# Normalising on ScalarE in one stage, POOL's bias product behind the router, and unread matrix products in both routers of a two-layer decoder

## The chip, the cores and the metric

The kernel runs on one core of a Trainium2 chip. A core has TensorE (PE, matrix products, with its weight load PEld), VectorE (DVE), ScalarE (ACT), GpSimd (POOL) and SyncE (SP, which issues most transfers). Each has its own instruction queue and works it off in order; semaphores tie them together. The metric is the device time of one execution in microseconds; lower is better. The kernel before took 1095.07 us in the median of three runs.

## The reference, cut to what matters

Sixteen sequences of 128 tokens with 128 features pass through two decoder layers. Each layer adds, to the residual `x`, a self-attention, a cross-attention and a mixture of experts, each on the normalised tokens:

```python
def _layernorm(x, axis=-1, eps=1e-05):
    m = jnp.mean(x, axis=axis, keepdims=True)
    v = jnp.var(x, axis=axis, keepdims=True)
    return (x - m) / jnp.sqrt(v + eps)

x = x + attn0(_layernorm(x))                 # 16 heads of 64
x = x + xattn0(_layernorm(x), ctx, mask)     # 16 heads of 8, 120 keys, mask, biases
x = x + ffn0(_layernorm(x))                  # 8 experts, each takes its best 512 tokens, gelu
x = x + attn1(_layernorm(x))
x = x + xattn1(ctx, _layernorm(x))           # one head of 128
x = x + ffn1(_layernorm(x))                  # 16 experts in 4 groups, top 4 per token, and a shared one

# ffn0's router and bias
scores = softmax(xt @ Wr); G, idx = top_k(scores.T, 512)
X_e = gelu(X_in @ W1 + b1) @ W2 + b2         # b2 enters weighted with the gate G
```

## The kernel before, in words

The residual `m.X` stays in SBUF, one batch of 128 tokens by 128 features in 128 columns. The stages run one after the other, and in each the loop goes over the 16 batches (`for_batches`: two written out, a loop of two per turn, two written out). Each engine has its own function per stage (`cross0_tensor`, `cross0_scalar`, `cross0_vector`, `cross0_pool`, ...), so the order on an engine is the order in which that function issues; semaphores (`s["xn_ready"]` and so on) are counters that the other engines wait on.

**Normalising.** After a stage has added its output to a batch of `m.X`, DVE takes that batch's statistics. `moments_vector` turns those of batches 0 to 11 (part 0) and 12 to 15 (part 1) into mean and variance, and POOL's `moments_pool` (L232) raises the variance to the power -1/2, `m.rstd`. `normalise` (L239) then makes the normalised tokens of one batch on DVE, in a `scalar_tensor_tensor` with `rstd` spread over 128 columns as its second tensor. It waits for `rstd_ready` at batches 0 and 3. All six stages call it. PE transposes the result (`L343`, `L762`, `L1087`, `L1222` by stage) and ACT copies the transposed tokens out of PSUM.

**First cross-attention.** A batch is worked in four slots u of four heads. PE adds the mask by a product with the identity (L775), then the scores in three products (L80 to L82), transposes the exponentials of two slots earlier (L785) and multiplies the values (L795). DVE takes the maxima of each slot (L936), copies transposed probabilities (L942), and in slot 1 normalises the tokens of batch b + 2 (`tokens`, L239), in slot 2 makes the low part of the query (`low_q`, L950). ACT makes the exponentials (L863), and in slot 2 rounds a piece of W1 for the experts (L923). POOL, in `cross0_pool`, multiplies the high and the low part of the keys with the mask of heads (L1011, 128x1920 each) for a coming batch, and subtracts the rounded piece of W1 (L163). It begins them when ACT's piece is there (`split_hi`).

**Routers.** `router_tensor`, `router_scalar` and `router_vector` serve both layers. Per batch: tokens (L239), transposition (L1222), two copies by ACT (L1243, L1244), the low part by DVE (L1263), the product with the router's weights (L1230, 8 or 16 columns), and its copy (L1273). Then layer 0 goes to `route0_vector`: a softmax (L1311 to L1316), and a threshold for each expert, found bit by bit, in which each count is summed over partitions by a small product on PE (L1414); PE does the first experts' products (L80 to L82 and L1399) between. Twelve of these need no count, and the transposed score comes after six of them (L1427). Layer 1 goes to `route1_vector`, a chain of some 60 small DVE operations.

**POOL in layer 0's expert stage.** `route0_pool` spreads the bias b2 over the batches (L1363, 128x2048), and `split_attention1_pool` splits the value weights of the next attention in two casts (L159) and two subtractions (L163). Both stand in POOL's queue behind the moments of this stage and ahead of those of the next.

## Time and profile before

| | us |
|---|---|
| timed runs | 1097.09, 1078.03, 1095.07 (median 1095.07) |
| the profiled execution | 1080.3, of which 1078.4 are the span |
| first attention | 0 to 266 |
| first cross-attention | 266 to 423 |
| first router | 429 to 450 |
| threshold, experts of layer 0 | 450 to 671 |
| second attention | 671 to 903 |
| second cross-attention | 903 to 942 |
| second router and routing | 943 to 975 |
| experts of layer 1 | to 1078 |

The span is the time from the first to the last instruction. Stages overlap by some microseconds; the borders are those at which PE goes over. The mean granted clock of TensorE is 0.96 of its full speed. A busy share of PE of nine tenths or more is reached in most slices of the span; where it is not, another engine's instruction or the clock decides.

### The profile page before, as it was taken

The numbers are of one execution on the slowest core, as the hardware profiler recorded it, in microseconds if no ns is written. First come the engines' busy times: TensorE is split into PE (matmuls) and PEld (weight loads), VectorE is DVE, ScalarE is ACT, GpSimd is POOL, SyncE is SP. The second block draws the span as 40 slices with busy tenths as digits, with TensorE's granted clock in tenths as the row PEclk, the third lists the DMA queues.
The fourth block names the chain that finished last, engine by engine and source line by source line (L and its number), as shares of the span: only waits on it lengthen the run. The fifth ranks groups of instructions, "written<-read, shape, count | busy, mean of one in ns | idle before, by whom it ended". The sixth has DMA issues, their size and how long they took to land.

```text
span 1078.4 us, 28451 instructions
## 1 busy us (share of the span) xinstructions
PE 995.9 (92%) x10050; PEld 846.4 (78%) x10050; DVE 645.1 (60%) x1682; ACT 570.9 (53%) x2310; POOL 323.2 (30%) x231
## 2 busy tenths in 40 slices
PE   4999999998888898799999998899999998977998
PEld 3888888875666665599899998788888886756997
DVE  4777777776788887655611122566666666665433
ACT  2655656542777777444444443566555554543443
POOL 1323323236677784300000000232232236102332
PEclk9999999999899999599999999999999998958999
DMA  5222222233200000000000000000000001000000
GB/s 217 78 81 64 73 78 78 78 121 123 79 1 0 0 0 1 1 1 1 1 2 1 1 1 1 1 2 0 0 0 0 0 1 67 1 0 1 10 10 20
DMA packets 40031, 32.16 MB, mean 30 GB/s; under 512 B 34450, under 2 KB 35748, under 8 KB 39332
## 3 DMA queue, kind: packets, MB, share of 16 engines
q1 hardware_dynamic: 39364, 27.49, 8.1%
q0 software_dynamic: 608, 3.88, 1.0%
q8 instruction: 39, 0.64, 0.3%
q14 instruction: 20, 0.16, 0.0%
HBM read 21.92 MB, written 9.44 MB: 29 GB/s over the span
## 4 chain that ended last, share of the span: by engine, by line
PE 84%; DVE 6%; ACT 4%; issue 3%; POOL 1%; DMA 0%; DVEq 0%; ACTq 0%; SPq 0%; POOLq 0%
PE PJ L1399 11%; PE S L392 6%; PE PJ L372 6%; PE TP L404 6%; PE PJ L378 6%; PE MX L435 5%; PE S L80 3%; PE S L82 3%; PE S L81 3%; PE OV L1634 3%; PE OV L426 3%; PE OV L423 3%; PE PJ L80 2%; PE TP L80 2%; PE TP L81 2%
## 5 line engine op out<-in xcount | busy, mean ns | idle before, releaser
L500 ACT ACTIVATE arena<-S,small 128x128 f32<-128x128 f32 x512 | 180.9, 379 | 83.1 <-DVE small L586 83.1
L695 POOL TENSOR_TENSOR arena<-arena,small 128x512 f32<-128x512 f32 x128 | 133.1, 1040 | 304.6 <-DVE small L592 304.6
L1399 PEld LDWEIGHTS PJ<-W,arena 128*128 128x128 f32 x1024 | 122.7, 192 | 5.0 <-ACT arena L1466 0.3
L1399 PE MATMUL PJ<-W,arena 128*128 128x128 f32 x1024 | 123.2, 275 | 0.0
L586 DVE TENSOR_REDUCE small<-S 128x4 f32<-128x512 f32 x128 | 82.5, 686 | 56.8 <-PE S L392 56.8
L500 ACT ACTIVATION_READ_ACCUMULATOR arena<-S,small 128x1 f32 x512 | 111.9, 219 | 0.0
L232 POOL TENSOR_TENSOR rstd<-st,consts 128x12 f32<-128x12 f32 (+1 forms) x12 | 19.8, 1651 | 300.4 <-DVE st L224 300.4
L863 ACT ACTIVATE arena<-S,small 128x120 f32<-128x120 f32 x256 | 89.6, 377 | 35.0 <-DVE small L936 25.1
L1497 DVE SCALAR_TENSOR_TENSOR X<-PJ,arena,X 128x128 f32 (+1 forms) x96 | 27.0, 344 | 111.1 <-PE PJ L1399 111.1
L1466 ACT ACTIVATE arena<-S,b1T 128x512 f32<-128x512 f32 x64 | 43.8, 689 | 92.6 <-PE S L82 92.3
L522 ACT ACTIVATE arena<-PJ 128x512 f32<-128x512 f32 x64 | 38.3, 598 | 92.9 <-PE PJ L82 92.8
L598 DVE COPY arena<-TP 128x512 f32<-128x512 f32 x128 | 86.9, 679 | 0.2 <-PE TP L404 0.2
L392 PEld LDWEIGHTS S<-arena 64*128 64x128 f32 x1024 | 62.2, 187 | 23.6 <-issue 23.6
L392 PE MATMUL S<-arena 64*128 64x128 f32 x1024 | 74.4, 285 | 0.3 <-DVE arena L581 0.2
L372 PE MATMUL PJ<-XTs,wqkv 128*64 128x64 f32 x2048 | 72.1, 228 | 1.9 <-ACT arena L512 1.2
L372 PEld LDWEIGHTS PJ<-XTs,wqkv 128*64 128x64 f32 x2048 | 65.7, 142 | 8.6 <-issue 3.4
L404 PE MATMUL TP<-consts,arena 128*128 128x128 f32 x512 | 70.1, 280 | 0.2 <-POOL arena L695 0.2
L378 PE MATMUL PJ<-XTs,wqkv 128*128 128x128 f32 x512 | 68.3, 283 | 2.2 <-ACT arena L512 1.6
L239 DVE SCALAR_TENSOR_TENSOR xn<-X,mean,rstd 128x128 f32 (+1 forms) x80 | 65.2, 820 | 3.6 <-POOL rstd L232 3.6
L378 PEld LDWEIGHTS PJ<-XTs,wqkv 128*128 128x128 f32 x512 | 62.4, 196 | 5.8 <-ACT arena L512 4.8
L1011 POOL TENSOR_TENSOR Kblk_parts<-KT0hi,consts 128x1920 fp32r<-128x1920 f32 x16 | 54.3, 3396 | 38.2 <-ACT W1hi L923 35.8
L435 PE MATMUL MX<-w_o,arena 128*128 128x128 f32 x512 | 62.5, 275 | 0.8 <-DVE arena L607 0.8
(278 smaller groups left out, 2249.7 us busy)
## 6 DMA issues: line engine op xcount, KB each, us to landing
v_scratch<-arena SPq DMA_DIRECT2D x16, 512.0 KB, 2.6
arena<-v_scratch SPq DMA_DIRECT2D x16, 512.0 KB, 4.2
W<-in_W SPq DMA_DIRECT2D x2, 2048.0 KB, 10.4
wqkv<-in_wqkv POOLq DMA_DIRECT2D x1, 1536.0 KB, 6.8
W<-in_w13T POOLq DMA_DIRECT2D x1, 1152.0 KB, 5.9
X<-in_x SPq DMA_DIRECT2D x1, 1024.0 KB, 4.9
out<-X SPq DMA_DIRECT2D x4, 256.0 KB, 2.2
ctxT<-in_ctxT SPq DMA_DIRECT2D x1, 960.0 KB, 10.1
```

Source lines behind the costliest of these rows:

```text
L80: pe.matmul(out, lhsT[1], rhs[0], start=start, stop=False)
L372: ins = pe.matmul(bank[half * 64:half * 64 + 64, c * 64:c * 64 + 64], w[:, (2 * c + g) * 64:(2 * c + g) * 64 + 64], t.xT[p][:, half * 64:h ...
L378: ins = pe.matmul(bank[:, c * T:(c + 1) * T], w[:, chunk * 128:(chunk + 1) * 128], t.xT[p], start=True, stop=True)
L392: ins = pe.matmul(m.S[half][:, j * 128:(j + 1) * 128], t.Q[p][rows, pair], t.K[p][rows, pair], start=True, stop=True)
L404: ins = pe.transpose(m.TP[half][:, j * 128:(j + 1) * 128], t.P[u][:, j * 128:(j + 1) * 128], m.ident)
L435: ins = pe.matmul(m.MX[:, 0:D], t.OT[p][:, c * T:(c + 1) * T], m.w["w_o"][:, c * D:(c + 1) * D], start=(c == 0), stop=(c == 7))
L500: ins = act.activation(t.P[u][:, j * 128:(j + 1) * 128], m.S[u % 2][:, j * 128:(j + 1) * 128], ACT.Exp, bias=t.negmax[u][:, j:j + 1], accu ...
L586: v.tensor_reduce(t.negmax[u], m.S[u % 2][:, :].rearrange("p (j k) -> p j k", j=HU), AX.X, ALU.max, negate=True).then_inc(s["negmax_ready" ...
L598: v.tensor_copy(t.PT[u], m.TP[u % 2][:, :]).then_inc(s["probsT_ready"], 1)
L695: po.tensor_tensor(P, P, t.inverse[u].unsqueeze(2).to_broadcast([128, HU, 128]), ALU.mult)\
L863: ins = act.activation(t.P[u][:, j * KL:(j + 1) * KL], m.S[u % 2][:, j * KL:(j + 1) * KL], ACT.Exp, bias=t.negmax[u][:, j:j + 1], accum_ou ...
L1399: ins = pe.matmul(m.PJ[e % 2][:, i * D:(i + 1) * D], H[:, c * GT + i * T:c * GT + (i + 1) * T], m.w["W2"][:, (e * C0 + c) * D:(e * C0 + c ...
```

## The change

1. `cross0_vector` no longer normalises. DVE makes, in `cross0_shift_vector`, the vector -mean * rstd for all batches of a part (into `m.st1`), and ACT makes the tokens in `cross0_tokens_scalar`, as an activation Identity with `rstd` as scale and that vector as bias: two ahead of the loop, then batch b + 2 in slot 1 behind the query's two activations.
2. `normalise` is a `tensor_scalar` with `mean` and `rstd` as two scalars per partition, in the other five stages.
3. `route0_pool` waits for the last logits instead of `stream_ready`.
4. `router_tensor` issues, behind each batch's product, one product of 512 columns into each of the two banks `m.TP`: identity times the first 512 columns of the mask in bf16. Nothing reads them.

```diff
--- before.py
+++ after.py
@@ -236,8 +236,8 @@
 
     if isinstance(b, int) and b in (0, 3):
         v.wait_ge(m.rstd_ready, 2 * k + 1 + b // 3)
-    return v.scalar_tensor_tensor(dst, m.X[:, bass.ds(b * D, D)], m.mean[:, bass.ds(b, 1)],
-                                  m.rstd[:, bass.ds(b, 1)].to_broadcast([128, D]), ALU.subtract, ALU.mult)
+    return v.tensor_scalar(dst, m.X[:, bass.ds(b * D, D)], m.mean[:, bass.ds(b, 1)], m.rstd[:, bass.ds(b, 1)],
+                           ALU.subtract, ALU.mult)
 
 
 
@@ -727,7 +727,7 @@
 
 
 
-CR_SEMS = ["xn_ready", "xT_in_psum", "xT_ready", "q_proj", "q_high", "q_ready", "kblk_ready", "vblk_ready",
+CR_SEMS = ["shift_ready", "xn_ready", "xT_in_psum", "xT_ready", "q_proj", "q_high", "q_ready", "kblk_ready", "vblk_ready",
            "scores_ready", "negmax_ready", "exp_done", "probsT_in_psum", "probsT_ready", "av_done",
            "inv_done", "inv_ready", "invT_in_psum", "invT_ready", "oT_ready", "out_done", "res_done"]
 
@@ -850,6 +850,22 @@
     return bass.ds(b * (E0 * F0 // B), E0 * F0 // B)
 
 
+def cross0_shift_vector(v, m, part):
+    cols = part_columns(part)
+    v.wait_ge(m.rstd_ready, 3 + part)
+    v.scalar_tensor_tensor(m.st1[:, cols], m.mean[:, cols], -1.0, m.rstd[:, cols], ALU.mult, ALU.mult)\
+        .then_inc(m.cr["shift_ready"], 1)
+
+
+def cross0_tokens_scalar(act, m, b, p):
+    s, t = m.cr, cr_tiles(m)
+    if isinstance(b, int) and b in (0, 3):
+        act.wait_ge(s["shift_ready"], 1 + b // 3)
+    need(act, s["xT_in_psum"], b - 1)
+    act.activation(t.xn[p], m.X[:, bass.ds(b * D, D)], ACT.Identity, bias=m.st1[:, bass.ds(b, 1)],
+                   scale=m.rstd[:, bass.ds(b, 1)]).then_inc(s["xn_ready"], 1)
+
+
 def cross0_scalar(act, m):
     s, t = m.cr, cr_tiles(m)
 
@@ -897,6 +913,8 @@
 
     loaded(act, m, "x0")
     act.preload_act_table(ACT.Exp)
+    cross0_tokens_scalar(act, m, 0, 0)
+    cross0_tokens_scalar(act, m, 1, 1)
     take_xT(0)
     act.wait_ge(m.bias_scaled, 1)
     take_q(0, 0)
@@ -915,6 +933,8 @@
                 take_inverse(b - 1)
             if u == 1 and not known_last(b):
                 take_q(b + 1, 1 - p)
+            if u == 1 and not (isinstance(b, int) and b + 2 >= B):
+                cross0_tokens_scalar(act, m, b + 2, p)
             if u == 3 and not known_last(b):
                 place_values(b + 1, 1 - p)
             if u == 2:
@@ -941,10 +961,6 @@
         need(v, s["av_done"], n - 1)
         v.tensor_copy(t.PT[u % 2][0:KL, :], m.TP[u % 2][0:KL, :]).then_inc(s["probsT_ready"], 1)
 
-    def tokens(b, p):
-        need(v, s["xT_in_psum"], b - 1)
-        normalise(v, m, 1, b, t.xn[p]).then_inc(s["xn_ready"], 1)
-
     def low_q(b, p):
         v.wait_ge(s["q_high"], b + 1)
         v.tensor_tensor(t.qT[p][1], t.q[p], t.qT[p][0], ALU.subtract).then_inc(s["q_ready"], 1)
@@ -970,8 +986,7 @@
 
     loaded(v, m, "x0")
     scale_bias(v, m, "x0bq", XHD)
-    tokens(0, 0)
-    tokens(1, 1)
+    cross0_shift_vector(v, m, 0)
     low_q(0, 0)
 
     def slots(b, p):
@@ -984,8 +999,8 @@
                 take_probsT(n - 2, (u - 2) % U)
             if u == 1 and not known_first(b):
                 inverses(b - 1, 1 - p)
-            if u == 1 and not (isinstance(b, int) and b + 2 >= B):
-                tokens(b + 2, p)
+            if u == 1 and known_first(b):
+                cross0_shift_vector(v, m, 1)
             if u == 2 and not known_last(b):
                 low_q(b + 1, 1 - p)
             if u == 1 and known_last(b):
@@ -1228,6 +1243,8 @@
         pe.wait_ge(s["xT_ready"], k + 1)
         need(pe, s["logits_ready"], k - 1)
         pe.matmul(t.L[p][:, 0:E], t.xT[p], w[:, :], start=True, stop=True).then_inc(s["logits_done"], 1)
+        for bank in m.TP:
+            pe.matmul(bank[:, :], m.identb[:, :], m.maskb[:, 0:512], start=True, stop=True)
 
     transpose_tokens(0, 0)
     for_batches(pe, slots)
@@ -1358,7 +1375,7 @@
 def route0_pool(po, m):
 
     t = r0_tiles(m)
-    po.wait_ge(m.stream_ready, 3)
+    po.wait_ge(m.rt["logits_ready"], B)
     loaded(po, m, "ffn0")
     po.tensor_tensor(t.b2sel.rearrange("p (b d) -> p b d", b=B), m.w["b2rep"][:, :].unsqueeze(1).to_broadcast([128, B, D]),
                      m.headmask.unsqueeze(2).to_broadcast([128, B, D]), ALU.mult).then_inc(m.r0["b2_ready"], 1)
```

On ACT, in slots 1 and 2 of the cross-attention's loop, the token activation stands as follows. The names are `xn` for normalised tokens, `st` and `rstd` for bias and scale; line 863 of before is 879 here.

```order
L897 ACTIVATE arena<-small 128x4x4x8
L891 ACTIVATE arena<-PJ,x0bq 128x128
L892 ACTIVATE q_parts<-PJ,x0bq 128x128
L41 REGISTER_ALU
L865 ISA
L865 ACTIVATE xn<-X,st,rstd 128x128
L874 REGISTER_ALU
L41 REGISTER_ALU
L879 ACTIVATE arena,small<-S,small 128x120 x4
L904 ACTIVATE arena<-MX 128x128
L943 ISA
L943 ACTIVATE W1hi<-W 128x256
```

Before, the exponentials of slot 2 (here L879 in the row behind `xn`) followed the query's second activation directly.

On DVE, in the same loop, before the change (`q_parts` is the low query, `small` the maxima and sums):

```order
L936 TENSOR_REDUCE small<-S 128x4
L41 REGISTER_ALU
L942 COPY arena<-TP 120x512
L955 RECIPROCAL small<-small 128x16
L41 REGISTER_ALU
L239 ISA
L239 REGISTER_ALU
L239 SCALAR_TENSOR_TENSOR xn<-X,mean,rstd 128x128
L935 REGISTER_ALU
L936 TENSOR_REDUCE small<-S 128x4
L942 COPY arena<-TP 120x512
L950 TENSOR_TENSOR q_parts<-arena,q_parts 128x128
```

and now:

```order
L956 TENSOR_REDUCE small<-S 128x4
L41 REGISTER_ALU
L962 COPY arena<-TP 120x512
L971 RECIPROCAL small<-small 128x16
L955 REGISTER_ALU
L956 TENSOR_REDUCE small<-S 128x4
L962 COPY arena<-TP 120x512
L965 REGISTER_ALU
L966 TENSOR_TENSOR q_parts<-arena,q_parts 128x128
```

The normalising instruction between the reciprocal and the maxima of slot 2 is gone; nothing else changed its place.

On PE, in the routers, the loop's two batches are now (`MX` and `PJ` take the transposed tokens, `OV` and `PJ` the logits):

```order
L1237 MATMUL PJ<-consts,xn 128x128
L1243 REGISTER_ALU
L41 REGISTER_ALU
L1245 MATMUL OV<-Wr,XTs 128x8
L1247 MATMUL TP<-maskb,identb 128x512 x2
L1235 REGISTER_ALU
L1237 MATMUL MX<-consts,xn 128x128
L1245 MATMUL PJ<-Wr,XTs 128x8
L1247 MATMUL TP<-maskb,identb 128x512 x2
```

The rows L1247 are new, and each transposition behind them now follows two products of 512 columns.

On POOL the order is the same as before; only the wait of the bias product (L1363, now L1380) is another. The four splits of wv behind it, two casts and two subtractions, wait for it in POOL's queue and so move in time with it.

## Rows read from the trace of the kernel before

**Rows 1.** the page: busy time of each engine, share, instructions.
```profile
PE 995.9 (92%) x10050; PEld 846.4 (78%) x10050; DVE 645.1 (60%) x1682; ACT 570.9 (53%) x2310; POOL 323.2 (30%) x231
```

**Rows 2.** busy by stretch: length, PE, PEld, DVE, ACT, POOL, clock, DMA, GB/s.
```profile
26.00:232.00 206.00, 203.77 (x3807) 179.60 (x3807) 147.08 (x290) 122.78 (x564) 61.47 (x60) 1.00 0.26 75
...
266.00:423.00 157.00, 137.66 (x1115) 98.03 (x1115) 127.49 (x230) 118.94 (x663) 109.54 (x47) 0.97 0.04 14
...
432.00:455.00 23.00, 16.07 (x52) 12.46 (x53) 15.84 (x55) 8.76 (x30) 7.91 (x6) 0.50 0.00 1
...
942.00:960.00 18.00, 13.26 (x48) 10.17 (x47) 11.60 (x54) 6.58 (x30) 1.24 (x2) 0.50 0.00 0
```

**Rows 3.** L239 in the cross-attention: ns min/median/max, first and last start.
```profile
L239 DVE SCALAR_TENSOR_TENSOR xn<-X,mean,rstd x13: 2181/2357/2589, 284.1 to 401.8; 128x128 f32 x12, 128x128 f32<-128x128 f32 x1
```

**Rows 4.** timeline, cross-attention pass: start, length, engine, line, [idle before].
```profile
352.81 2.35 DVE L239 SCALAR_TENSOR_TENSOR xn<-X,mean,rstd 128x128 f32 x1
...
351.62 3.40 POOL L1011 TENSOR_TENSOR Kblk_parts<-KT0lo,consts 128x1920 fp32r<-128x1920 f32 x1
```

**Rows 5.** PE alone, a pass without the held instruction: length, busy, clock, DMA.
```profile
408.98:417.17 8.19, 8.19 (x73) 1.00 0.01 2
```

**Rows 6.** timeline of PE, a pass with it; one chain piece.
```profile
395.56 0.43 PE L795 MATMUL OV<-arena 120*32 120x128 f32 x8 [0.53 <-DVE arena L942]
...
396.64 0.37 PE L775 MATMUL S<-maskb,identb 128*128 x1 [0.65 <-ACT arena L863]
...
359.28 0.26 PE PJ L762
```

**Rows 7.** timeline of the pass without it: ACT, PE and DVE.
```profile
412.79 0.39 ACT L863 ACTIVATE arena<-S,small 128x120 f32<-128x120 f32 x1
...
414.15 0.31 ACT L888 ACTIVATE arena<-MX 128x128 f32<-128x128 f32 x1
...
414.69 0.38 PE L775 MATMUL S<-maskb,identb 128*128 128x480 bf16 x1
...
413.27 0.29 DVE L950 TENSOR_TENSOR q_parts<-arena,q_parts 128x128 fp32r<-128x128 f32 x1
```

**Rows 8.** timeline at the cross-attention's start, DVE and PE.
```profile
265.86 2.06 DVE L239 SCALAR_TENSOR_TENSOR xn<-X,mean,rstd 128x128 f32<-128x128 f32 x2
...
267.80 0.30 PE L762 MATMUL PJ<-consts,xn 128*128 128x128 f32 x1 [2.56 <-DVE xn L239]
```

**Rows 9.** timeline in the first router: DVE and POOL.
```profile
432.69 3.60 DVE L239 SCALAR_TENSOR_TENSOR xn<-X,mean,rstd 128x128 f32<-128x128 f32 x1 [1.01 <-POOL rstd L232]
...
432.55 3.60 POOL L1363 TENSOR_TENSOR arena<-b2rep,consts 128x2048 f32<-128x2048 f32 x1
...
438.87 1.35 DVE L239 SCALAR_TENSOR_TENSOR xn<-X,mean,rstd 128x128 f32 x1
...
438.81 1.26 POOL L163 TENSOR_TENSOR wv_lo<-wqkv,wv_hi 128x512 fp32r<-128x512 f32 x1
```

**Rows 10.** one line of PE in the first router's and second router's loop.
```profile
L1222 PE MATMUL MX<-consts,xn x4: 474/474/475, 442.2 to 448.1; 128*128 128x128 f32 x4
...
L1222 PE MATMUL MX<-consts,xn x5: 473/475/475, 950.4 to 958.5; 128*128 128x128 f32 x5
```

**Rows 11.** chain of waits (start, length): 512-column products around 456 us.
```profile
451.49 0.43 PE S L81
...
456.75 0.23 PE S L81
```

**Rows 12.** timeline behind the first router's last product, DVE and PE.
```profile
450.98 0.29 DVE L1312 TENSOR_TENSOR arena<-arena,small 128x128 f32<-128x128 f32 x1
...
452.26 0.29 DVE L1316 TENSOR_TENSOR arena<-arena,small 128x128 f32<-128x128 f32 x1
...
456.13 0.28 PE L1414 MATMUL MX<-small,consts 128*128 128x1 f32 x2
```

**Rows 13.** timeline of PE in the second router, its one long wait.
```profile
947.42 0.47 PE L1222 MATMUL PJ<-consts,xn 128*128 128x128 f32 x1 [1.68 <-DVE xn L239]
```

## The prediction, made before the kernel ran

> **What bounds the kernel now.** I read the page first, then the busy time by stretch, then one instruction's source view, then timelines. On the page TensorE (PE) is busy 92% of the span [rows 1], so an edit pays only where PE stands still or runs at its low clock. By stretch [rows 2] the first attention is PE's own (203.77 of 206.00 us): whatever VectorE (DVE) saves there is hidden. Slack lies in three places that the change touches: the first cross-attention (137.66 of 157.00 us), the first router (16.07 of 23.00, clock 0.50) and the second (13.26 of 18.00, clock 0.50).
>
> In the cross-attention line L239, the normalising instruction, ran 13 times at 2357 ns in the median between 284.1 and 401.8 us [rows 3]: a pitch of (401.8 - 284.1) / 12 = 9.8 us. The timeline says why it is slow: at 352.81 it waits inside its own duration for POOL's key block, 351.62 plus 3.40 us, and ends at 355.16, 0.14 us behind it [rows 4]. What DVE has queued behind it are the maxima, so PE then stands twice in a pass, 0.53 us for copied probabilities and 0.65 us for ACT's exponentials [rows 6]. The pass from 408.98 to 417.17 us has no L239 (no tokens are left to normalise): PE is busy for all of its 8.19 us [rows 5]. That pass is also without the token transposition, 0.26 us in the chain [rows 6]. So PE's own floor for a full pass is 8.19 + 0.26 = 8.45 us.
>
> **Part 1: tokens of the cross-attention go to ScalarE (ACT).** L239 leaves DVE; ACT gets one activation a batch. Its price by the nearest ACT rows: four exponentials with their four accumulator reads took 414.15 - 412.79 = 1.36 us, 0.34 each pair [rows 7]; I take 0.3. Its cover: in that pass PE's product that needs those exponentials started at 414.69, 0.54 us behind 414.15, and PE never waited [rows 5, 7]. So 0.3 fits into 0.54. POOL's key blocks stay; what could be held next is low_q, the subtraction L950 with two SBUF inputs, which started unheld at 413.27 [rows 7]. In the faster pass it comes some 0.5 us ahead of a block's end, by my count of one pass (the split of W1 follows exponentials of slot 2, the two blocks take 6.8 us); DVE reached its next maxima with about that much idle time, so I charge nothing. Gain: 13 x (9.8 - 8.45) = 17.6 us, which is also the upper bound, since PE's work stays. Lower bound: if the 0.3 of ACT and a hold of low_q both come through with 0.3 each, 13 x 0.75 = 9.8 us. I take 17.6, since the pass without L239 has every other instruction.
> At the start [rows 8] the first L239 is held until POOL's block ends (267.5), PE starts at 267.80. The new small product of mean and rstd on DVE (two SBUF inputs, 128x12) would be held as long, and ACT's activation comes behind it: +0.4 us. If the small one is not held, -1.2.
>
> **Part 2: the shorter normalise in the other stages.** No row shows the tensor_scalar form on 128x128 from SBUF to SBUF; bounds are nothing and half of the unheld 0.35 us of today. First and second attention: zero, PE is full. The pipeline of the second cross-attention has 16 of them, so between 0 and -2.8 us; I take -0.5, since most are beside PE's work there. In the routers PE gets longer (part 4), so nothing.
> The Trainium skill says, in "VectorE: DVE Perf Modes", section on Mode 2x_2P, that a one-source fp32 instruction in SBUF streams through both read ports at two elements a cycle. No row of this case shows it; by that rate, an estimate from the page, it would save some 0.07 us per instruction and leave the sum within 0.5 us.
>
> **Part 3: POOL's bias product waits for the last logits.** Today it lies on one L239 of the router: 3.60 us instead of 0.35, and the split of wv behind it holds another for 1.35 [rows 9]. Both holds go: -3.25 - 1.0 = -4.25 us. But POOL's four splits are queued behind the bias product and move with it. The new place is the stretch where DVE makes the softmax and the threshold's first counts. L1312 and L1316, both tensor_tensor with two SBUF inputs, start at 450.98 and 452.26 unheld [rows 12]. POOL will start its 3.60 us about 0.35 before L1312's turn: held 3.25. L1316 then meets the first cast and subtraction (1.26 us [rows 9]): held another 0.8, and the first threshold operation may meet the second subtraction, 0.8 again. From there to the first count's product I reckon 1.9 us (transposition, copy, compare, sum). First threshold product: 450.98 + 3.25 + 1.28 + 0.8 + 1.9 + 0.8 = 459.0 instead of 456.13: +2.9 us, with PE meanwhile idle, since it has only twelve 512-column products that do not need the threshold and only six ahead of the score.
> That a plain tensor_tensor is held is not shown by any row: L239 is the only one caught. The Trainium skill, "SBUF — State Buffer", section "SBUF: two separate sides", says that a DVE instruction with two SBUF inputs and a GpSimd instruction exclude each other for their whole length; the held L239, 0.14 us behind POOL's end, agrees. By that rule the place of the stall moves; without it the opening costs nothing and gains PE's clock, below.
>
> **Part 4: two unread products of 512 columns per batch in both routers.** Price of one: 0.43 us at the low clock, 0.23 at the full one [rows 11]. PE has today a batch in 5.9 / 6 = 0.98 us in the first router and 8.1 / 8 = 1.01 in the second [rows 10], nearly all of it PE's work at clock 0.50. At 0.50 a batch becomes 0.98 + 0.86 = 1.84 us. At the full clock PE's old part halves to about 0.55, plus 0.46: 1.01. So the filler costs 0.86 a batch until the clock rises and nothing behind. In the trace the clock rose at about 456 us, some 5 us after PE had become dense at 450.7 [rows 2, 11]. The first two batches' fillers fall into the wait for the second part of rstd (1.01 us [rows 9], 1.68 on PE [rows 13]); I count three more batches at the low clock, 3 x 0.87 = 2.6 us, and eleven at 0.04: 3.0 us per router. In the first router the twelve products behind it then run at 0.23 instead of 0.43, a gain that the wait for the score (part 3) eats; in the second the serial routing on DVE follows, so the 3.0 stay.
>
> **Sum**, against the profiled execution, 1080.3 us: -17.6 + 0.4 - 0.5 (cross-attentions) - 4.25 + 3.0 + 2.9 (first router) + 3.0 (second) = -13.0, so **1067 us**. Of the three timed runs one (1078.03) lies where the profiled one does, two lie 17 us above, so the median of 1095.07 is not what this sum starts from.
>
> **Rivals.**
> A. The forecast, with the stall gone from the cross-attention and the routers slightly dearer: 1067 us. Chance 0.38.
> B. The stall comes back in the cross-attention at low_q or as ACT's turn, at the lower bound: 1067 + 7.8 = 1075 us. For it: POOL is busy 7.6 us of every pass. Against: DVE idled ahead of several maxima in the pass without L239. Chance 0.14.
> C. The upper level of the timed runs is the same hold, worse: 17 us over 13 passes is 1.3 us a pass. Then it goes with L239, and the median falls from 1095 to 1067, 2.6%. For it: the size fits, and nothing else in the profile waits in so even a pattern. Against: the profile shows only the lower level. Chance 0.20.
> D. A plain tensor_tensor is not held. Then part 3 costs nothing (-2.9), the twelve products behind the router keep their 12 x 0.20 = 2.4 us, and the start gives 1.6: 1060 us. This is against the page on SBUF. Chance 0.10.
> E. Slower. The clock does not rise in the routers, since PE still waits in every batch for ACT. Then 14 batches in each pay 0.86: 24 us instead of 6.0, and the idle time in part 3 starts the experts at the low clock for another 5 us: 1067 + 18 + 5 = 1090 us, 0.9% slower than the profiled one. It turns the sign once the routers together cost 19 us instead of 6. For it: both routers stand at 0.50 throughout. Against: PE at that clock would have 1.84 us of work a batch and nothing to wait for. Chance 0.10.
> F. As A, but the upper level stays and holds the median: 1067 + 16 = 1083 us. Chance 0.08.
>
> **Range and chances.** 1056 to 1084 us takes in A, B, C, D and F with an uncertainty of some 4 us each and leaves E out. A measurement of this kernel tells about 2% from no change. Faster by over 2%: all of C, a quarter of A, half of D: 0.35. Slower by over 2%: the tail of E, 0.03. Within 2%: 0.62.
>
> **What the next profile would show.** Right: L239's successor on ACT near 0.3 us, thirteen passes at 8.4 to 8.6 us, PE's two idle rows gone; no 3.60 us instruction on DVE in the router, but L1312's successor at over 3 us and PE idle for some 4 us ahead of the score's transposition; the routers' clock at 0.50 for their first third and then 1.00, at a pitch near 1.0 us. Wrong: passes above 8.9 us with a held low_q (B), the routing's tensor_tensor at 0.29 us (D), a pitch of 1.8 us at clock 0.50 to the end (E). The number fails most easily where ACT has less than 0.3 us to spare, since that counts 13 times.

## The result, and the profile after

| | us |
|---|---|
| changed kernel, four runs | 1062.8, 1063.53, 1083.7, 1083.28 |
| kernel before, four runs | 1097.09, 1078.03, 1095.07, 1078.5 |
| ratio at the lower level of each | 0.9854, interval 0.9837 to 0.9871 |
| profiled: time and span | 1062.8 and 1061.0 (before 1080.3 and 1078.4) |

The kernel became 1.5% faster: more than its noise, and less than the 2% that the forecast set as the border of "no change". Both kernels come out at two levels, 17 to 21 us apart; "at the lower level" below is the median of the runs there, and ratios to the kernel before use those runs alone. The forecast was -13.0 us against the profiled execution, measured were -17.5.

The first row of the page, busy time by engine (us, share of the span, instructions), which answers [rows 1]:

```profile
PE 998.2 (94%) x10114; PEld 841.6 (79%) x10114; DVE 617.1 (58%) x1668; ACT 576.3 (54%) x2326; POOL 323.5 (30%) x231
```

By stretch, columns as in [rows 2] (the granted clock is the third number from the end):

```profile
26.00:232.00 206.00, 204.21 (x3808) 179.72 (x3808) 146.68 (x291) 122.56 (x561) 62.03 (x60) 1.00 0.26 75
288.00:396.00 108.00, 106.42 (x899) 76.24 (x892) 79.37 (x163) 96.96 (x537) 94.15 (x38) 1.00 0.00 0
417.00:420.00 3.00, 2.87 (x11) 1.91 (x12) 1.59 (x8) 0.89 (x4) 0.00 (x0) 0.50 0.03 5
420.00:423.00 3.00, 3.00 (x14) 2.06 (x13) 1.74 (x9) 0.89 (x4) 0.00 (x0) 0.50 0.00 0
425.00:431.00 6.00, 5.93 (x35) 3.26 (x35) 4.39 (x21) 3.10 (x14) 0.00 (x0) 1.00 0.00 0
437.00:441.00 4.00, 3.63 (x11) 2.94 (x12) 2.44 (x11) 2.64 (x4) 2.06 (x3) 0.58 0.00 0
```

The first attention is PE's as before. In the first cross-attention (288 to 396) PE now works 106.42 of 108 us. The router (413 to 431) is at the low clock until 423.8 us and at the full one behind that.

The tokens' new instruction, by its line (count, duration ns as minimum/median/maximum, first and last start), and low_q, which took over as the held one:

```profile
L865 ACT ACTIVATE xn<-X,st,rstd x16: 478/517/519, 267.6 to 388.3; 128x128 f32 x12, 128x128 f32<-128x128 f32 x4
L966 DVE TENSOR_TENSOR q_parts<-arena,q_parts x16: 282/460/1176, 270.1 to 397.4; 128x128 fp32r<-128x128 f32 x16
```

The timelines of DVE, POOL and PE (start, duration, engine, line, operation; in brackets idle time and its releaser), at the start of the cross-attention and behind the router:

```profile
264.14 3.40 POOL L1026 TENSOR_TENSOR Kblk_parts<-KT0lo,consts 128x1920 fp32r<-128x1920 f32 x1
265.89 1.67 DVE L856 SCALAR_TENSOR_TENSOR st<-mean,rstd 128x12 f32<-128x12 f32 x1
268.23 0.30 PE L762 MATMUL PJ<-consts,xn 128*128 128x128 f32 x1 [2.97 <-ACT xn L865]
...
431.60 3.61 POOL L1380 TENSOR_TENSOR arena<-b2rep,consts 128x2048 f32<-128x2048 f32 x1 [15.05 <-DVE arena L1290]
431.87 3.48 DVE L1329 TENSOR_TENSOR arena<-arena,small 128x128 f32<-128x128 f32 x1
435.90 1.26 POOL L163 TENSOR_TENSOR wv_lo<-wqkv,wv_hi 128x512 fp32r<-128x512 f32 x1
436.33 0.97 DVE L1333 TENSOR_TENSOR arena<-arena,small 128x128 f32<-128x128 f32 x1
437.37 0.33 PE L1444 MATMUL MX<-consts,arena 128*128 128x128 f32 x1 [4.12 <-DVE arena L1333]
```

These are the pictures that were forecast: the small product L856 ends at 267.56, as POOL's block does (267.54), L1329 ends at 435.35, 0.14 us behind POOL's bias product, and PE idles 4.12 us ahead of the score's transposition. The other two long instructions on DVE there are L1333 (0.97 us, beside a subtraction of POOL's splits) and L1341 (0.87 us instead of 0.16, beside the next one).

Stage lengths read from the same starts of PE in each trace (first product of one stage to that of the next; the first experts' stretch runs from the router's first transposition to the second attention's):

| us | before | changed | tokens_only | bias_early | no_filler | bias_sliced | best |
|---|---|---|---|---|---|---|---|
| first cross-attention | 161.4 | 145.1 | 145.0 | 146.6 | 146.7 | 146.5 | 144.1 |
| router 0 and experts | 243.6 | 243.7 | 242.4 | 241.0 | 243.4 | 237.6 | 238.5 |
| second attention | 231.5 | 231.2 | 232.5 | 231.4 | 232.6 | 231.4 | 232.5 |
| second cross-attention | 39.2 | 37.6 | 38.3 | 57.0 | 57.0 | 57.0 | 37.0 |
| router 1 to the experts' output product | 43.4 | 43.5 | 42.8 | 43.7 | 43.2 | 43.5 | 43.5 |

The 57.0 us in the fourth row of bias_early, no_filler and bias_sliced are where the upper level lies (experiments 6, 10 and 12); their other rows are comparable. The first row has 145 us in two traces and 146.5 to 146.7 in three, all with the same code in that stage: the difference is TensorE's clock at its start (below, at part 1).

### The profile page after: what moved, and what is told of

The parts are those of the page before. It is cut to its first block, busy times and chain, and to the rows that moved or that the text cites. A ratio compares the mean times of both kernels' runs of the same rounds, so it can differ in the third digit from the quotient of the medians.

```text
span 1061.0 us, 28581 instructions
## 1 busy us (share of the span) xinstructions
PE 998.2 (94%) x10114; PEld 841.6 (79%) x10114; DVE 617.1 (58%) x1668; ACT 576.3 (54%) x2326; POOL 323.5 (30%) x231
## 4 chain that ended last, share of the span: by engine, by line
PE 87%; DVE 5%; ACT 4%; issue 2%; POOL 1%; DMA 0%; ACTq 0%; SPq 0%; DVEq 0%; POOLq 0%
PE PJ L1416 11%; PE S L392 6%; PE PJ L372 6%; PE TP L404 6%; PE PJ L378 6%; PE MX L435 5%; PE S L80 3%; PE S L82 3%; PE S L81 3%; PE OV L1651 3%; PE OV L426 3%; PE OV L423 3%; PE PJ L80 3%; PE TP L80 2%; PE TP L82 2%; PE TP L81 2%
## 5 line engine op out<-in xcount | busy, mean ns | idle before, releaser
L500 ACT ACTIVATION_READ_ACCUMULATOR arena<-S,small 128x1 f32 x512 | 111.9, 219 | 0.0
L879 ACT ACTIVATE arena<-S,small 128x120 f32<-128x120 f32 x256 | 91.0, 400 | 15.0 <-DVE small L956 14.8
L1483 ACT ACTIVATE arena<-S,b1T 128x512 f32<-128x512 f32 x64 | 43.7, 690 | 92.8 <-PE S L82 92.6
L522 ACT ACTIVATE arena<-PJ 128x512 f32<-128x512 f32 x64 | 38.3, 598 | 92.6 <-PE PJ L82 92.6
L879 ACT ACTIVATION_READ_ACCUMULATOR arena<-S,small 128x1 f32 x256 | 62.9, 246 | 0.0
L404 PEld LDWEIGHTS TP<-consts,arena 128*128 128x128 f32 x512 | 55.6, 142 | 8.4 <-POOL arena L695 0.5
## 6 DMA issues: line engine op xcount, KB each, us to landing
W<-in_W SPq DMA_DIRECT2D x2, 2048.0 KB, 10.5
```

Source lines behind the costliest of these rows:

```text
L404: ins = pe.transpose(m.TP[half][:, j * 128:(j + 1) * 128], t.P[u][:, j * 128:(j + 1) * 128], m.ident)
L500: ins = act.activation(t.P[u][:, j * 128:(j + 1) * 128], m.S[u % 2][:, j * 128:(j + 1) * 128], ACT.Exp, bias=t.negmax[u][:, j:j + 1], accu ...
L879: ins = act.activation(t.P[u][:, j * KL:(j + 1) * KL], m.S[u % 2][:, j * KL:(j + 1) * KL], ACT.Exp, bias=t.negmax[u][:, j:j + 1], accum_ou ...
```

## The experiments

**1. tokens_only.** The kernel before with part 1 alone (the first cross-attention's hunks of the diff above, nothing else).

> The kernel before with part 1 alone: the cross-attention's tokens on ACT, the old normalise form, POOL's bias product at its old place, no unread products. Theory (part 1 carries the change): passes of the first cross-attention at 8.6 to 8.7 us as in the changed kernel, its last product 15.9 us earlier than before, everything behind it as before: 1080.3 - 15.9 = 1064.4 us, 1.6 us above the changed kernel's profiled 1062.8. Rival 1 (the parts together give a real gain of their own): over 1067 us. Rival 2 (parts 2 to 4 together cost something): under 1062 us.

Measured: 1062.6 us at the lower level (four runs, 1062.1 to 1063.2), ratio to before 0.9848 (0.9831 to 0.9866). That is the changed kernel's time. Part 1 carries all of the gain; parts 2 to 4 together are worth nothing that can be measured. It is 1.8 us below the theory's 1064.4: beside the cross-attention, three stages came out 1.2, 0.9 and 0.6 us shorter than before, and the second attention 1.0 longer.

**2. no_filler.**

```diff
-        for bank in m.TP:
-            pe.matmul(bank[:, :], m.identb[:, :], m.maskb[:, 0:512], start=True, stop=True)
```

> The changed kernel without the unread products of both routers. Theory (they pay for themselves and no more): the routers' clock stays at 0.50 and a batch at 0.98 us; first router from first transposition to last logits 17.0 us instead of 18.0, second 17.2 instead of 17.8, and the threshold's first steps some 1 us dearer at the low clock: 1062.8 - 1.0 - 0.6 + 1.5 = 1062.7 us, within 1.5. Rival 1 (the forecast's price of 3.0 a router): 1057 us. Rival 2 (they keep the clock up for what follows): 1066 us or more, with the experts' first products at 0.43 us for longer than in the changed kernel.

Measured: 1064.0 us at the lower level (five runs, 1062.3 to 1065.3), 0.9857 (0.9838 to 0.9876), not told apart from the changed kernel. By stage the unread products cost 0.3 us both in router 0 with its experts (243.7 against 243.4) and in router 1 (43.5 against 43.2).

**3. bias_early.**

```diff
-    po.wait_ge(m.rt["logits_ready"], B)
+    po.wait_ge(m.stream_ready, 3)
```

> The changed kernel with POOL's bias product back at its old place, at the end of the cross-attention. Theory (the move is a trade of one hold for another): the router again has an instruction of DVE of 3.6 us and one of 1.3, and takes 3.5 to 4.3 us longer; the softmax behind it falls from 8.6 to 5.7 us between the last logits and the first threshold product, at the full clock 0.5 less still: 1062.8 + 3.9 - 3.5 = 1063.2 us, within 1.5. Rival (as the prediction had it, the hold in the router is worth more than the one behind it by 1.3): 1064 to 1065 us. If the router hides the hold because PE has two more products per batch to do: 1060 us.

Measured: 1063.0 us (1062.7 to 1063.3; three runs; the other three at 1078.6, 1078.7 and 1081.3), same time as the changed kernel. But the stage itself is 2.7 us shorter with the bias product at its old place (241.0 against 243.7): from the last logits product to the threshold's first product 4.1 us instead of 9.1, against 2.3 more in the router. The total doesn't show it. In this trace the first cross-attention is 1.5 us longer, by its clock at the start (part 1 below); whether that also holds for the three runs at 1063 us no trace shows. Its router holds the new form of the normalising instruction just as it held the old one, here DVE of this kernel and of tokens_only:

```profile
418.17 3.55 DVE L239 TENSOR_SCALAR xn<-X,mean,rstd 128x128 f32<-128x128 f32 x1 [1.00 <-POOL rstd L232]
```

```profile
416.38 3.62 DVE L239 SCALAR_TENSOR_TENSOR xn<-X,mean,rstd 128x128 f32<-128x128 f32 x1 [0.99 <-POOL rstd L232]
```

**4. stt_form.**

```diff
-    return v.tensor_scalar(dst, x_b, mean_b, rstd_b, ALU.subtract, ALU.mult)
+    return v.scalar_tensor_tensor(dst, x_b, mean_b, rstd_b.to_broadcast([128, D]), ALU.subtract, ALU.mult)
```

> The changed kernel with the old three-operand form of the normalising instruction in the attentions, the second cross-attention and the routers. Theory (the form is worth nothing): 0.35 us instead of 0.34 per instruction where it isn't held, same time as the changed kernel within 1 us. Rival (the shorter form is held less often, which gave the 1.6 us of the second cross-attention): that stage takes 39.1 us instead of 37.6 between its first product and the router's first transposition, 1064.4 us.

Measured: lower level 1064.8 us (three runs: 1061.9, 1064.8, 1065.0), 0.9868 (0.9847 to 0.9890). The profiled execution is one of 1061.9, faster than the changed kernel's, and its second cross-attention takes 37.7 us, not 39.1. So the form is not what shortened that stage. The three times alone would not say so: their median lies where the rival put it (1064.4), 1.6 us above the changed kernel's two (1062.8 and 1063.5), with 3 us between the fastest and the other two. The medians over the instruction say the same: 346 ns in the new form, 352 and 350 in the old, here the changed kernel's and tokens_only's rows of L239:

```profile
L239 DVE TENSOR_SCALAR xn<-X,mean,rstd x64: 329/346/721, 12.5 to 942.4; 128x128 f32 x48, 128x128 f32<-128x128 f32 x16
```

```profile
L239 DVE SCALAR_TENSOR_TENSOR xn<-X,mean,rstd x64: 334/352/3620, 12.4 to 941.9; 128x128 f32 x48, 128x128 f32<-128x128 f32 x16
```

**5. bias_sliced.**

```diff
-    po.wait_ge(m.rt["logits_ready"], B)
-    po.tensor_tensor(b2sel (128x2048), ...).then_inc(m.r0["b2_ready"], 1)
+    for i in range(8):
+        po.wait_ge(m.r0["counted"], 2 * i + 2)
+        ins = po.tensor_tensor(b2sel[:, 256 * i:256 * (i + 1)], ...)
+    ins.then_inc(m.r0["b2_ready"], 1)
+    po.wait_ge(m.r0["gate_ready"], 1)
```

> The changed kernel with POOL's bias product cut into eight products of two batches each, one behind every second count of the threshold search, and POOL's splits of the second attention's wv behind the router's gate. Theory (a two-input operation of DVE is held by one of POOL for that one's whole length, so only the length of a single POOL operation counts): the softmax has no DVE instruction above 0.5 us, from the last logits to the first threshold product 5.7 us instead of 8.6, and each slice of 0.45 us ends ahead of the next two-input instruction of the search, whose steps stay at 1.8 us: the profiled time falls by 2.9 + 0.5 (the clock falls for a shorter time) to 1059.4 us. Rival (any POOL work beside the search holds it): eight steps longer by 0.45 each, the gain is eaten: 1062 to 1063 us.

The last line moves POOL's splits of wv too: they now come behind the gate.

Measured: 1057.4 us at the lower level (1057.0 to 1064.2; five runs), 0.9812 (0.9787 to 0.9838): 5.4 us below the changed kernel's profiled 1062.8, where 3.4 were expected. DVE, POOL and PE in the new opening, and the stretch behind it:

```profile
431.96 0.29 DVE L1329 TENSOR_TENSOR arena<-arena,small 128x128 f32<-128x128 f32 x1
433.24 0.29 DVE L1333 TENSOR_TENSOR arena<-arena,small 128x128 f32<-128x128 f32 x1
433.58 0.33 PE L1448 MATMUL MX<-consts,arena 128*128 128x128 f32 x1 [0.26 <-DVE arena L1333]
436.67 0.61 POOL L1381 TENSOR_TENSOR arena<-b2rep,consts 128x256 f32<-128x256 f32 x1 [18.87 <-DVE arena L1342]
```

```profile
433.00:440.00 7.00, 6.65 (x39) 5.18 (x38) 3.65 (x23) 4.69 (x7) 0.61 (x1) 1.00 0.00 1
```

L1329 is 0.29 us instead of 3.48, PE's wait 0.26 instead of 4.12, and the clock stays at 1.00, where the changed kernel had 0.58 (437 to 441). The first threshold product comes 4.1 us behind the last logits product instead of 9.1. Router and experts take 6.1 us less. Of these 4.9 lie in the opening. The other 1.2 lie in the router ahead of it, which the slices don't touch: its clock was back 7.4 us behind the first transposition (414.58), in the changed kernel 10.5 us behind it (413.33). So with the product whole, all that the router gains by the move (2.3 us) and more goes into the softmax and the low clock behind it. Of the holds there 3.2 us were the bias product's (L1329) and 1.4 us the splits' (L1333 and L1341); this kernel removes both and doesn't tell apart what each was worth in time.

**6. x1_warm.** Seven unread 512-column products at the start of the second cross-attention:

```diff
 def transpose_tokens(b, p):          # in cross1_tensor
+    if isinstance(b, int) and b <= 4:
+        fill(pe, m, [m.S[1]], 3 if b == 0 else 1)
     pe.wait_ge(s["xn_ready"], b + 1)
```

> The changed kernel with seven more unread products of 512 columns in the second cross-attention: three ahead of its first token transposition, one ahead of each of the next four. In the traces at the upper level the clock stayed at 0.50 from 891 us to that stage's end, which took 57.0 us instead of 37.6; nothing else was longer. Theory (the two levels are whether TensorE's clock comes back in this stage, which is a near thing with products of 128 columns): with wide products in its idle places at the start the clock stays or comes back in every run, and all runs lie at 1061 to 1064 us, none near 1083. Rival 1 (the level is set by something outside the kernel): the upper level comes as often as before, near 1083 us. Rival 2 (seven products are not enough to change it): the same.

Measured: 1062.0 to 1064.1 us in all five runs. Beside them, however, none of nine runs of the kernel before was at its upper level either, and one of six of bias_sliced, so these five alone prove little; experiments 10 and 12 do. The stretches of PE in that stage, from the traces of bias_early (upper level) and of this kernel:

```profile
892.00:900.00 8.00, 8.00 (x33) 6.72 (x33) 4.54 (x15) 4.41 (x20) 7.35 (x11) 0.50 0.01 3
900.00:920.00 20.00, 20.00 (x79) 16.67 (x79) 9.18 (x36) 8.58 (x36) 0.00 (x0) 0.50 0.00 0
920.00:940.00 20.00, 20.00 (x77) 16.66 (x76) 8.78 (x37) 7.39 (x30) 0.00 (x0) 0.50 0.00 1
```

```profile
892.00:900.00 8.00, 7.62 (x50) 5.79 (x50) 5.91 (x20) 5.69 (x26) 7.04 (x11) 1.00 0.06 23
900.00:920.00 20.00, 19.70 (x134) 16.00 (x133) 13.35 (x60) 13.47 (x61) 2.17 (x3) 1.00 0.00 1
```

At the upper level PE is busy for all of 48 us and stays at 0.50. The stage's 57.0 - 37.6 = 19.4 us agree with the distance between the levels (20.3 us in the changed kernel, 19.2 in tokens_only; 15.6 to 18.3 in bias_early, where no run at the lower level has a trace).

**7. gaps_warm.** Unread products in four waits, through the same `fill`: 4 ahead of each router's first transposition, 12 ahead of the score's, 10 ahead of the last experts' first product and 16 in the wait behind it.

> The changed kernel with unread products in TensorE's waits instead of only beside its work: four ahead of each router's first transposition (wait of 1.0 us), twelve ahead of the score's transposition (4.1 us), ten ahead of the last experts' first product (2.8 us) and sixteen in the wait behind it (5.0 us). Theory (the clock falls because of these waits, and what follows pays for some 10 us): both routers at 1.00 from the start, eight batches at 0.92 us instead of 1.31 in each (-3.1 each); the products behind the two waits of the last experts at 0.23 us instead of 0.43 (15 and 12 of them, -5.4); opening -0.8: 1062.8 - 12.4 = 1050.4 us where nothing else is late, 1054 us where the serial work of DVE behind each takes half. Rival (the clock falls all the same, or the products end after the wait they fill): 1062 to 1064 us.

Measured: 1063.0 us (1062.5 to 1064.5; four runs): the rival. In router 0 the clock did hold at the start, but PE's wait for the second part of rstd lets it fall:

```profile
418.71 0.33 PE L1242 MATMUL PJ<-consts,xn 128*128 128x128 f32 x1 [1.46 <-DVE xn L239]
```

Behind it two batches are 1.31 us apart again until the clock returns. The 1.8 us that router 0 and its experts gained (241.9 against 243.7) went back in a first cross-attention of 146.7 us and a second one of 38.4. At the last experts the products ahead of the second wait did run at the full clock, and ended at 951.2 us instead of 954.0. But the wait ends with DVE's routing, and this ends when it did before; PE's first product behind it, in the changed kernel and here:

```profile
959.00 0.80 PE L80 MATMUL TP<-w13hi,XTparts 128*128 128x512 f32 x1 [5.01 <-DVE arena L1736]
```

```profile
958.94 0.79 PE L80 MATMUL TP<-w13hi,XTparts 128*128 128x512 f32 x1 [4.23 <-DVE arena L1747]
```

What the clock saved only made the wait longer, 7.7 us instead of 5.0; sixteen products at 0.23 us cover half of it, and the clock was at 0.50 again behind it (960 to 964). Of the 5.4 us that were expected here, the 15 products ahead of the wait (3.0 us) could bring nothing with DVE's chain as it stands.

**8. all_warm.** Experiments 5, 6 and 7 in one kernel (4 products instead of 12 ahead of the score's transposition), and the start of experiment 9.

> Sliced bias product, the products of the two kernels before this one (four instead of twelve ahead of the score's transposition, since its wait is shorter), and the second half of POOL's key block for batch 1 of the first cross-attention behind the second part of rstd, so that it doesn't hold the shift vector on DVE (1.67 us). Theory: 3.4 from the slices, 1.5 from the start, 8 to 12 from the clock: 1046 to 1050 us, in every run. Rival (as of each one alone): 1060 us, in two levels.

Measured: 1050.9, 1056.7, 1059.3, 1060.9, 1061.5 us. The profiled one is the fastest, with a mean clock of 0.993; it falls to 0.50 only at the start of the second attention (648 to about 651 us), in router 1 and behind the last experts' wait; the other runs' mean clocks are 0.979 to 0.984. So nearly the whole sum of the edits (1046 to 1050) is there in one run of five; in the others, by their mean clock, it is low for longer, where no trace shows.

**9. best_no_x1.** bias_sliced, the second half of POOL's key block for batch 1 moved behind its second part of rstd, and the shift vector's second part on DVE one slot earlier, behind the first maxima instead of the second:

```diff
+            if u == 0 and known_first(b):      # cross0_vector; was u == 1
+                cross0_shift_vector(v, m, 1)
     ...
     block(0, 0)                                # cross0_pool
-    block(1, 1)
+    half(1, 1, 0)
     ...
     attention1_loads_pool(po, m, a)
+    half(1, 1, 1).then_inc(s["kblk_ready"], 1)
```

> The sliced bias product and the later half key block at the first cross-attention's start, on the changed kernel; no unread products beyond its own. Theory: 1057.4 us (the sliced kernel's lower level) less 2.8 for the start (first transposition at 265.4 instead of 268.2 us) = 1054.6 us at the lower level, and an upper level some 20 us above in a part of the runs. Rival (the start's gain is taken back by the key blocks that now come later): 1057 us.

Measured: 1056.3 to 1063.0 us in five runs (median 1059.1), one run at 1080.3. The 1054.6 of the theory came in no run. The profiled execution of 1059.1 shows the rival in another form: the clock is low from about 266.5 us on, and the shift vector's second part meets the moved half block. On DVE and by stretch:

```profile
270.70 4.11 DVE L856 SCALAR_TENSOR_TENSOR st<-mean,rstd 128x4 f32<-128x4 f32 x1
```

```profile
266.00:270.00 4.00, 2.53 (x8) 1.81 (x8) 0.99 (x8) 1.37 (x7) 0.90 (x1) 0.56 0.00 0
270.00:278.00 8.00, 6.21 (x19) 4.36 (x18) 6.70 (x6) 4.23 (x23) 4.76 (x4) 0.50 0.68 263
```

**10. best.** The same with six unread products at the start of the second cross-attention.

> The kernel before this one with six unread products at the start of the second cross-attention (two ahead of its first transposition, one ahead of each of the next four). Theory: 1054.6 us in every run, none near 1075. Rival (they don't act on the level): the same share of runs near 1075 us as without them.

Measured: 1055.4, 1055.6, 1056.0, 1056.0, 1060.2, 1060.5 us; none at an upper level, while 6 of 17 runs of the kernel before beside it were. Median 1056.0, ratio at the lower level 0.9808 (0.9784 to 0.9832). Where the profiled run (1055.6) differs from the one of experiment 9 is the first cross-attention, 144.1 against 149.3 us. There the clock did not fall, and the shift vector's second part ran ahead of the half block, unheld:

```profile
270.70 0.16 DVE L856 SCALAR_TENSOR_TENSOR st<-mean,rstd 128x4 f32<-128x4 f32 x1
```

```profile
266.00:270.00 4.00, 1.93 (x10) 1.42 (x10) 1.06 (x9) 2.22 (x9) 1.16 (x2) 1.00 0.00 0
270.00:278.00 8.00, 6.22 (x50) 4.51 (x48) 5.26 (x10) 7.38 (x42) 6.82 (x5) 1.00 0.70 260
```

The clock comes first in this chain, and the hold behind it. The first scores' products L80 to L82, ahead of the first maxima, end at 269.9 us here and at 270.1 in experiment 9, where they had started 0.55 us earlier (the first of them takes 0.56 us here and 0.93 there). So the shift vector starts 1.24 us ahead of the half block here (270.70 and 271.94) and is not held, and 0.67 us ahead in experiment 9 (270.70 and 271.37) and is held. The traces of experiments 8 and 11 repeat both: 1.23 us ahead at clock 1.00, 0.16 us long, and 0.68 us ahead at the low clock, 4.12 us long.

**11. best_no_router.** Experiment 10 without part 4.

> The same without the two unread products per batch in both routers. Theory (with no hold behind the router, TensorE's clock now carries over into the threshold search, so they are worth something there): the search's first products at 0.43 us again for some 5 us, 1.5 to 2.5 us slower than with them, 1056 to 1057 us. Rival (they only pay for themselves, as beside the whole product of POOL): 1054.6 us, or less by 1.6, what they cost in the two routers.

Measured: three runs at 1055.4 to 1055.7 and three at 1059.8 to 1060.0 us, about as with part 4 (four and two). The profiled one is of the slower three; its first cross-attention takes 149.0 us (144.1 with part 4), and its first stretches are:

```profile
266.00:270.00 4.00, 1.94 (x6) 1.42 (x7) 0.99 (x8) 2.20 (x9) 1.15 (x2) 0.70 0.00 0
270.00:274.00 4.00, 3.39 (x11) 2.23 (x9) 3.33 (x2) 1.64 (x9) 3.98 (x4) 0.50 0.45 138
```

By stage part 4 saves 1.0 us in router 0 and its experts (238.5 against 239.5) and costs 0.5 in router 1 (43.5 against 43.0). Small: not 1.5 to 2.5.

**12. before_x1_warm.** The edit of experiment 6 on the kernel before.

> The kernel before with seven unread products at the start of its second cross-attention and nothing else changed. Theory (its upper level lies in that stage too): all runs at the lower level, 1077 to 1081 us, also where runs of the kernel before beside it come out near 1096. Rival: the upper level appears as often as in the kernel before.

Measured: 1074.9 to 1077.0 us in twelve runs of twelve, median 1076.0, ratio to the lower level of the kernel before 0.9975 (0.9966 to 0.9985); of the 17 runs of the kernel before beside it, 6 were at 1095 to 1098. If runs are independent, twelve would all miss a level of that share once in some 200 times: (11/17) to the power 12. With experiments 6, 8, 10 and 11, none of 34 runs with these products was at an upper level. The traces show where the lower level gained 2.4 us (1078.45 to 1076.0); kernel before, then this one, both from the stage's first products on:

```profile
904.00:914.00 10.00, 8.46 (x38) 6.94 (x39) 5.68 (x23) 5.31 (x23) 6.80 (x9) 0.66 0.29 118
```

```profile
902.00:912.00 10.00, 8.74 (x52) 6.37 (x53) 7.41 (x29) 6.14 (x27) 7.27 (x10) 1.00 0.28 116
```

The stage takes 37.0 instead of 39.2 us.

## Why the prediction was right, and where its terms were not

The class (within 2%) and the range held, and the main mechanism was right: the held L239 set the pass of the cross-attention, and taking it off DVE gives the gain. The size was 4.5 us short, and that it was no more is in part luck, since terms that were wrong cancel.

- **Part 1, forecast -17.6 + 0.4.** The stage is 16.3 us shorter, and its start came 0.43 us later, as said. Thirteen passes took 126.4 us before (281.55 to 407.98) and 111.7 now (280.38 to 392.12): -14.7. Two things are missing. The passes before were 9.73 us in the mean, not 9.8 each; and they are 8.59 now, not 8.45 (the first 7.75, the steady ones 8.66). Of the 0.21 us between a steady pass and the forecast's floor PE idles (95.32 - 93.87) / 11 = 0.13; the other 0.08 is work that the floor lacked:

```profile
296.80:392.12 95.32, 93.87 (x797) 67.16 (x793) 70.26 (x144) 85.92 (x475) 82.66 (x34) 1.00 0.00 0
```

  ACT's token took 0.52 us (its next instruction starts 0.39 behind it) instead of 0.3, and low_q was held by about 0.18 in the median (460 ns instead of 282). Both point to rival B, at about a fifth of its price of 0.6 a pass; which of them makes PE's idle time is not shown.

  The remaining -1.6 lies ahead of those passes (12.15 us from the stage's first product to 280.38, instead of 13.75 to 281.55) and was in no term. It is the clock, and luck: the stretch from 270 to 278 us in the kernel before, in the changed kernel and in bias_early, whose first cross-attention is the changed kernel's and which took 13.76 us there:

```profile
270.00:278.00 8.00, 7.02 (x21) 5.23 (x21) 3.37 (x13) 4.39 (x25) 2.26 (x3) 0.50 0.53 194
```

```profile
270.00:278.00 8.00, 6.82 (x35) 4.98 (x35) 4.30 (x15) 5.49 (x31) 2.26 (x3) 0.79 0.51 188
```

```profile
270.00:278.00 8.00, 6.62 (x19) 4.90 (x20) 2.97 (x12) 4.88 (x26) 2.26 (x3) 0.50 0.48 181
```

- **Part 2, forecast nothing to speak of.** Right: 346 ns instead of 350. The rate of two elements a cycle that the Trainium skill gives ("VectorE: DVE Perf Modes", Mode 2x_2P) doesn't show: by the prediction's estimate from that page, 0.07 us less, it would have been some 0.28 us. And the hold is the same (3.55 against 3.62 us), so the form saves no hold either.
- **Second cross-attention, forecast -0.5, measured -1.6.** The step that failed is its cause: I read the stage as DVE's, but it was the clock. The first 10 us at a mean clock of 0.66 (904 to 914, the row under experiment 12) are 6.8 us at the half clock; in the changed kernel it was at 0.95 for 4 us and at 0.81 for 8, which makes 3.4 us. With the old form stt_form takes 37.7 us and tokens_only 38.3. That this execution of the changed kernel got the shorter stretch is luck too, as far as the runs show.
- **Part 3, forecast -4.25 + 2.9 = -1.35.** The opening came as forecast (+3.0 from the last logits' copy to the first threshold product against the kernel before). The step that failed is the router's side. Against bias_early the move costs 2.7 us in this stage instead of gaining: in the router only 2.3 of the 4.25 us come back, and the opening costs 4.9 (9.1 us instead of bias_early's 4.1). The low clock behind the hold, which I had left out, is part of these 4.9. Why the router gives back so little is not shown; PE has its unread products to do there. Sum and sign of this term were wrong.
- **Part 4, forecast +3.0 a router.** Measured +0.3 each against no_filler. The step that failed is the low-clock batch: I took 1.84 us, it was 1.31. PE in the changed kernel's router, one batch at clock 0.50:

```profile
418.58 0.42 PE L1237 MATMUL MX<-consts,xn 128*128 128x128 f32 x1
418.80 0.43 PE L1245 MATMUL PJ<-Wr,XTs 128*128 128x8 f32 x2
419.08 1.01 PE L1247 MATMUL TP<-maskb,identb 128*128 128x512 bf16 x2
419.89 0.42 PE L1237 MATMUL PJ<-consts,xn 128*128 128x128 f32 x1
```

From start to start the transposition takes 0.22 us, the router's product 0.28, the two unread ones 0.81. I had added 0.86 to a pitch of 0.98, taking all of it for work; only 0.50 was, the rest was the end of one product being waited for by ACT and DVE, and the unread ones filled it. For that reason it cost little that the clock came back some 10 us behind the first batch, not 5.
- **Net.** The two routers with what follows came to +0.1 each, where -4.25 + 3.0 + 2.9 = +1.65 and +3.0 stood: 4.45 us too dear, as large as the whole miss of 4.5; the first cross-attention (1.3 too cheap) and the second one with the second attention (1.4 too dear) cancel.
- **Rivals C to F.** D stood nearest in number (1060) and is refuted: the plain tensor_tensor L1329 was held, 3.48 us instead of 0.29. E is refuted by the routers' clock, back at 423.8 us. Of F the first half came: the upper level stayed, 20 us above the lower in the changed kernel. C (the level is the hold of L239) is refuted: the hold gone, the level is as far away as before. It is the second cross-attention's clock (57.0 us of stage at 0.50).

**Still open:** what makes the clock come back in the second cross-attention in one run and not in the next. The edit that removes it shows the place, not the trigger. The same holds for the 4.5 us between the two groups of runs of experiments 10 and 11. Four traces place them in the first cross-attention's start: where the clock falls at 266 to 268 us the shift vector is held and the stage takes 149 us, where it doesn't fall it takes 144. But PE's work up to 267 us is the same in the traces of both experiments, and the clock falls in one alone. It is open too why a DVE instruction that starts 0.67 us ahead of POOL's is held and one 1.24 us ahead is not.

## What to carry to other kernels

A two-input DVE instruction beside a POOL instruction costs the rest of POOL's whole instruction; moving POOL's work only moves the bill, cutting it and releasing each slice where DVE waits for another engine takes it away (4.9 us in the opening here, where moving gave nothing). Before an edit is priced by adding work to a pitch, take the engine's own busy time in that pitch: what was waiting is free. Before a wait is filled to save the clock, look at what ends the wait: where it is another engine's chain, faster work ahead of it only makes the wait longer. Where a kernel's runs come at two levels, take profiles at both and compare stage lengths. Here it was one stage at the low clock, and six or seven unread products at its start were worth more (19 us in a third of the runs) than the change under study.

## What the runs showed of the hardware that I had not expected

- In the second cross-attention PE was busy without a gap for 48 us at a granted clock of 0.50 (1.2 GHz), all with products of 128 columns or fewer, while the same products in the changed kernel's trace were at 1.00 (2.4 GHz) for all but 3.4 us of the stage. The Trainium skill ("TensorE: Matmul & The Clock Gate", Part 1) says that the number of products that run slow at a start changes from run to run of one kernel, and that this is worth under 1% of a span; the first agrees (3.4 us at the low clock in one trace of this stage, 6.8 in another, all but its start in three), the second does not: the difference is 19.4 of 1062.8 us, 1.8%.
- Holding by POOL also caught a plain `tensor_tensor` (L1329, 3.48 us instead of 0.29), one of 128x12 and of 128x4 elements (1.67 and 4.11 us instead of 0.16), and a `tensor_scalar` with one tensor and two per-partition scalars (3.55 us). One with an input in PSUM ran unheld beside POOL's block (347.66, 3.40 us): L983 at 350.11, 0.29 us. The Trainium skill ("SBUF — State Buffer", "SBUF: two separate sides") has the lock for two SBUF inputs, and these agree; for the `tensor_scalar` it has it only where that runs in a two-port mode, whose speed L239 did not show.
- An ACT Identity of 128x128 with scale and bias per partition takes 0.52 us, an exponential of 128x120 0.36: the tokens on ACT cost one and a half times those on DVE (0.35 unheld), and PE's idle time of 0.13 a pass is the most that they cost.
